# Mixture-of-experts stage: three unequal groups of token columns in place of four equal ones

## The diff under test

The 64 columns are cut into three groups of 28, 24 and 12, with 31, 27 and 15 tiles: 73 a layer in place of 76. A list is built in pieces of at most 16 columns (16 and 12 for the first group, 16 and 8 for the second, 12 for the last); the two pieces of the first group both come before the first tile, one after the other, in the same buffers. The one-hot tiles of the slot's number are 62, 54 and 30 wide by group in place of 38. The sums of the group before begin at the third tile of a group (fetch) and are spread over its tiles but the last: 28 columns over 24 tiles, then 24 over 12 tiles, two in each. In a tile with two sums, PE does the first `back` between `up` and `down`. 12 columns are left after the last tile. The fetch has 5 buffers (YG) in place of 3.

```diff
 SLOT = 256
-GROUPS_T = 4
-GROUP_N = NB // GROUPS_T
-GROUP_TILES = 2 * GROUP_N * P // SLOT + EXPERTS - 1
 SLOT_SUB = SLOT // P
-GROUP_COLS = GROUP_TILES * SLOT_SUB
-GROUP_SLOTS = GROUP_TILES * SLOT
+GROUP_SIZES = (28, 24, 12)
+GROUPS_T = len(GROUP_SIZES)
+GROUP_AT = [sum(GROUP_SIZES[:k]) for k in range(GROUPS_T + 1)]
+GROUP_TILES = [2 * n * P // SLOT + EXPERTS - 1 for n in GROUP_SIZES]
+TILE_AT = [sum(GROUP_TILES[:k]) for k in range(GROUPS_T + 1)]
+MOST = max(GROUP_TILES)
+LIST_N = 16
+LISTS = [(gr, a, min(a + LIST_N, n)) for gr, n in enumerate(GROUP_SIZES) for a in range(0, n, LIST_N)]
+FIRST_LISTS = sum(gr == 0 for gr, a, b in LISTS)
...
-        NT_ = GROUPS_T * GROUP_TILES
-        XG, WB, YG = 4, 3, 3
+        NT_ = TILE_AT[GROUPS_T]
+        XG, WB, YG = 4, 3, 5
...
-        IN, OUT = 4, GROUP_N // 4
+        IN, OUT, COLS = 4, LIST_N // 4, MOST * SLOT_SUB
...
-        lo1, hi1 = sb("lo1", [P, CH, OUT, P, IN], BF16), sb("hi1", [P, CH, OUT, GROUP_COLS, IN], BF16)
-        hi2 = sb("hi2", [P, CH, OUT, 2, GROUP_COLS, IN], BF16)
-        ids_f, ids = sb("ids_f", [P, GROUPS_T, GROUP_COLS]), sb("ids", [P, GROUPS_T, GROUP_COLS], I32)
+        lo1, hi1 = sb("lo1", [P, CH, OUT, P, IN], BF16), sb("hi1", [P, CH, OUT, COLS, IN], BF16)
+        hi2 = sb("hi2", [P, CH, OUT, 2, COLS, IN], BF16)
...
-        def fetch_of(t):
-            gr, j = divmod(t, GROUP_TILES)
-            return (gr - 1) * GROUP_N + j - 3 if gr > 0 and 3 <= j < 3 + GROUP_N else None
-
-        def sum_of(t):
-            return fetch_of(t - 1) if t > 0 else None
-        summed = [sum_of(t) for t in range(NT_) if sum_of(t) is not None]
-        fetched = [fetch_of(t) for t in range(NT_) if fetch_of(t) is not None]
-        late_sums, late_fetches = range(len(summed), NB), range(len(fetched), NB)
+        def place(t):
+            gr = sum(t >= at for at in TILE_AT[1:GROUPS_T])
+            return gr, t - TILE_AT[gr]
+
+        def group_of(c):
+            return sum(c >= at for at in GROUP_AT[1:GROUPS_T])
+
+        def width(gr):
+            return GROUP_TILES[gr] * SLOT_SUB
+
+
+
+        FIRST, RATE = 2, 2
+
+        def fetches(t):
+            gr, j = place(t)
+            n = GROUP_TILES[gr] - FIRST - 1
+            if gr == 0 or not 0 <= j - FIRST < n:
+                return range(0)
+            size, at = GROUP_SIZES[gr - 1], GROUP_AT[gr - 1]
+            spread_n = min(size, RATE * n)
+            return range(at + (j - FIRST) * spread_n // n, at + (j - FIRST + 1) * spread_n // n)
+
+        def sums(t):
+            return fetches(t - 1) if t > 0 else range(0)
+        in_time = [c for t in range(NT_) for c in fetches(t)]
+        late = range(len(in_time), NB)
+        assert in_time == list(range(len(in_time)))
...
-                    done = (c // GROUP_N + 1) * GROUP_TILES
-                    if c % GROUP_N == 0:
+                    gr = group_of(c)
+                    done = TILE_AT[gr + 1]
+                    if c == GROUP_AT[gr]:
                         pool.wait_ge(y_stored[0], 16 * ((done + 1) // 2))
                         pool.wait_ge(y_stored[1], 16 * (done // 2))
                     if c >= YG:
...
-                def list_of(gr):
-                    pe.wait_ge(one_s, CH * (gr + 1))
-                    pe.wait_ge(two_s, CH * 2 * (gr + 1))
-                    if gr > 0:
+                def list_of(p):
+                    gr, lo_, hi_ = LISTS[p]
+                    pe.wait_ge(one_s, CH * (p + 1))
+                    pe.wait_ge(two_s, CH * 2 * (p + 1))
+                    if gr > 0 and lo_ == 0:
                         pe.wait_ge(idf_s, gr)
-                    last = CH * GROUP_N - 1
                     for k in range(CH):
-                        for n in range(GROUP_N):
+                        for n in range(hi_ - lo_):
                             o, i = divmod(n, IN)
-                            at = k * GROUP_N + n
-                            mm = pe.matmul(bank[:, TURN, 0:2 * GROUP_COLS], lo1[:, k, o, :, i], hi2[:, k, o, :, :, i],
-                                           start=at == 0, stop=at == last)
+                            mm = pe.matmul(bank[:, TURN, 0:2 * width(gr)], lo1[:, k, o, :, i], hi2[:, k, o, :, 0:width(gr), i],
+                                           start=k == 0 and lo_ + n == 0, stop=k == CH - 1 and lo_ + n == GROUP_SIZES[gr] - 1)
                     mm.then_inc(listed, 1)
...
-                list_of(0)
+                for p in range(FIRST_LISTS):
+                    list_of(p)
                 turn(0)
                 turn(1)
                 pe.wait_ge(pos_s, 1)
                 up(0)
                 for t in range(NT_):
-                    if 0 < t < GROUPS_T:
-                        list_of(t)
-                    if t == GROUPS_T:
+                    if 0 < t <= len(LISTS) - FIRST_LISTS:
+                        list_of(FIRST_LISTS + t - 1)
+                    if t == TILE_AT[1]:
                         pe.wait_ge(idf_s, GROUPS_T)
                     if t + 2 < NT_:
                         turn(t + 2)
                     if t + 1 < NT_:
                         up(t + 1)
+                    for c in sums(t)[:-1]:
+                        back(c)
                     down(t)
-                    if sum_of(t) is not None:
-                        back(sum_of(t))
-                for c in late_sums:
+                    for c in sums(t)[-1:]:
+                        back(c)
+                for c in late:
...
-                def list_of(gr):
-
-
-                    here = slice(gr * GROUP_N, (gr + 1) * GROUP_N)
-                    if gr > 0:
-                        dve.wait_ge(listed, gr)
+                def list_of(p):
+
+
+                    gr, lo_, hi_ = LISTS[p]
+                    here, n, wide = slice(GROUP_AT[gr] + lo_, GROUP_AT[gr] + hi_), (hi_ - lo_) // IN, width(gr)
+                    if p > 0:
+                        dve.wait_ge(listed, p)
                     for k in range(CH):
-                        for part, (out, width) in enumerate(((lo1, P), (hi1, GROUP_COLS))):
-                            numbers = num_b[:, :, 0:width].to_broadcast([P, OUT, width, IN])
-                            fields = field_b[:, part, k, here].rearrange("p (g o e) -> p g o e", o=1, e=IN).to_broadcast([P, OUT, width, IN])
-                            dve.tensor_tensor(out[:, k], numbers, fields, ALU.is_equal).then_inc((one_s, idx_s)[part], 1)
-                    dve.wait_ge(idx_s, CH * (gr + 1))
+                        for part, (out, w_) in enumerate(((lo1, P), (hi1, wide))):
+                            numbers = num_b[:, :, 0:w_].to_broadcast([P, n, w_, IN])
+                            fields = field_b[:, part, k, here].rearrange("p (g o e) -> p g o e", o=1, e=IN).to_broadcast([P, n, w_, IN])
+                            dve.tensor_tensor(out[:, k, 0:n, 0:w_], numbers, fields, ALU.is_equal).then_inc((one_s, idx_s)[part], 1)
+                    dve.wait_ge(idx_s, CH * (p + 1))
                     for k in range(CH):
-                        dve.tensor_scalar(hi2[:, k, :, 0], hi1[:, k], part_f[:], None, ALU.mult).then_inc(two_s, 1)
-                        dve.tensor_tensor(hi2[:, k, :, 1], hi1[:, k], col_b[:].to_broadcast([P, OUT, GROUP_COLS, IN]), ALU.mult).then_inc(two_s, 1)
+                        dve.tensor_scalar(hi2[:, k, 0:n, 0, 0:wide], hi1[:, k, 0:n, 0:wide], part_f[:], None, ALU.mult).then_inc(two_s, 1)
+                        dve.tensor_tensor(hi2[:, k, 0:n, 1, 0:wide], hi1[:, k, 0:n, 0:wide], col_b[:, lo_ // IN:hi_ // IN].to_broadcast([P, n, wide, IN]), ALU.mult).then_inc(two_s, 1)
...
-                list_of(0)
+                for p in range(FIRST_LISTS):
+                    list_of(p)
                 dve.wait_ge(owner_s, EXPERTS + 2)
                 take_weights(0)
                 ids_of(0)
@@ -2107,18 +2139,22 @@
                 dve.tensor_reduce(gate_of[:], share[:], AX.X, ALU.add).then_inc(share_s, 1)
                 dve.wait_ge(share_s, 2 * CH + 1)
                 for t in range(NT_):
-                    if 0 < t + 1 < GROUPS_T:
-                        list_of(t + 1)
-                    if sum_of(t) is not None:
-                        weigh(sum_of(t))
+                    if FIRST_LISTS + t < len(LISTS):
+                        list_of(FIRST_LISTS + t)
+                    for c in sums(t):
+                        weigh(c)
+                    for c in sums(t)[:-1]:
+                        add_residual(c)
                     add_bias(t)
-                    if 0 < t < GROUPS_T:
-                        ids_of(t)
+                    if 0 < t <= len(LISTS) - FIRST_LISTS:
+                        gr, lo_, hi_ = LISTS[FIRST_LISTS + t - 1]
+                        if hi_ == GROUP_SIZES[gr]:
+                            ids_of(gr)
                     if t + WB < NT_:
                         take_weights(t + WB)
-                    if sum_of(t) is not None:
-                        add_residual(sum_of(t))
```

(70 more changed lines are left out.)

14 lines of the change are left out of this document (7 added, 7 removed).

## The computation

```python
topk_s, topk_i = jax.lax.top_k(scores, TOP_K)      # TOP_K = 2
w = jax.nn.softmax(topk_s, axis=-1)
out = jnp.zeros_like(x)
for ei in range(NUM_EXPERTS):                      # 4
    g = jnp.where(topk_i == ei, w, 0.0).sum(-1)
    hh = jax.nn.gelu(x @ W1[ei] + b1[ei], approximate=False)   # 256 -> 512
    out = out + g[..., None] * (hh @ W2[ei] + b2[ei])          # 512 -> 256
return out
```

## Where the time went without the edit

| quantity | value |
|---|---|
| median time of 3 runs | 5819.5 us |
| profiled execution, its own time | 5815.38 us |
| its span in the profile | 5813.8 us |
| PE busy | 4456.7 us (77%) |
| DVE busy | 4337.9 us (75%) |
| POOL busy | 3459.5 us (60%) |
| ACT busy | 2635.5 us (45%) |
| `up` matmuls (L1819), both layers | 2432, 555.0 us |
| `down` matmuls (L1830), both layers | 2432, 549.7 us |
| second layer's experts, 5400 to 5600 us | PE busy 200.00, POOL 97.29, DVE 90.06, ACT 59.50 us of 200; granted clock 1.00; DMA share 0.44 |
| second layer's experts, 5770 to 5814 us | PE busy 10.58, POOL 26.19, DVE 19.15 us of 44; granted clock 0.50; DMA share 0.49 |

### Profiler output for the unedited kernel

One profiled execution on the slowest core, in us unless ns is written; L12 is line 12 of the kernel. 1 busy time (PEld: TensorE's weight loads), 2 busy tenths in 40 slices (PEclk: granted clock), 3 DMA queues, 4 the chain that ended last, 5 costly groups with the idle time before them and its releaser, 6 DMA issues. The chain is left out here.

```text
span 5813.8 us, 62896 instructions
## 1 busy us (share of the span) xinstructions
PE 4456.7 (77%) x18614; PEld 2850.8 (49%) x18614; DVE 4337.9 (75%) x7043; ACT 2635.5 (45%) x4207; POOL 3459.5 (60%) x2267
## 2 busy tenths in 40 slices
PE   5788888888888888755767799935657377669997
PEld 2233333333333333335767688833544366658885
DVE  5988888888888889589877534456987988763444
ACT  5566666666666665354444232313316244423221
POOL 4888888888888889407885244420000588713444
PEclk7788888888888888886886899967878589769998
DMA  1111111111111111171000134441216300012444
GB/s 52 40 40 40 40 40 37 40 40 40 40 40 40 40 40 37 57 153 29 5 5 4 57 98 129 129 163 60 80 44 181 41 5 5 5 36 80 128 130 136
DMA packets 225608, 350.19 MB, mean 60 GB/s; under 512 B 80640, under 2 KB 130816, under 8 KB 222992
## 3 DMA queue, kind: packets, MB, share of 16 engines
q1 hardware_dynamic: 168976, 235.25, 13.8%
q0 software_dynamic: 56320, 111.36, 7.6%
HBM read 254.22 MB, written 92.27 MB: 60 GB/s over the span
## 5 line engine op out<-in xcount | busy, mean ns | idle before, releaser
L676 DVE TENSOR_TENSOR_SCAN mamba_hb<-mamba_dA,mamba_state,mamba_bank 128x512 f32<-128x512 f32 x1024 | 1255.0, 1267 | 71.4 <-ACT mamba_dA L560 17.0
L1581 PE MATMUL g_edges_near_sum<-g_edges_rhs,g_edges_lo 128*128 128x200 f32 (+10 forms) x2816 | 596.6, 373 | 261.9 <-DVE g_edges_rhs L1463 155.8
L258 POOL TENSOR_TENSOR mamba_hc_hi<-mamba_hb,mamba_c_ring 128x1024 f32<-128x1024 f32 x256 | 603.0, 2356 | 253.8 <-DVE mamba_hb L676 253.8
L672 DVE TENSOR_TENSOR mamba_bank<-mamba_dtu,mamba_bank 128x1024 f32<-128x1024 f32 x512 | 628.3, 1227 | 102.1 <-POOL mamba_dtu L243 30.9
L1581 PEld LDWEIGHTS g_edges_near_sum<-g_edges_rhs,g_edges_lo 128*128 128x128 f32 x2816 | 526.3, 244 | 285.2 <-issue 157.1
L560 ACT ACTIVATE mamba_dA<-mamba_dt,mamba_a_neg 128x512 f32<-128x512 f32 x1024 | 654.8, 711 | 4.1 <-POOL mamba_dt L238 3.0
L1751 POOL DMA_INDIRECT g_experts_xg<-g_rows,g_experts_ids x304 | 308.4, 1015 | 563.1 <-PE g_experts_bank L1808 437.5
L376 PE MATMUL mamba_bank<-mamba_hc_lo,mamba_ident 128*128 128x512 f32 x1024 | 588.6, 703 | 58.8 <-POOL mamba_hc_lo L254 58.8
L262 POOL TENSOR_TENSOR mamba_y_hi<-mamba_y_hi,mamba_hc_hi 128x1024 f32<-128x1024 f32 x256 | 601.6, 2350 | 20.2
L254 POOL TENSOR_TENSOR mamba_hc_lo<-mamba_hb,mamba_c_ring 128x1024 f32<-128x1024 f32 x256 | 602.1, 2352 | 4.0 <-DVE mamba_hb L676 4.0
L1819 PE MATMUL g_experts_bank<-g_experts_xs,g_experts_w 128*128 128x256 f32 x2432 | 555.0, 382 | 0.0
(11 more groups left out here) (383 smaller groups left out, 7733.9 us busy)
## 6 DMA issues: line engine op xcount, KB each, us to landing
mamba_c_ring<-mamba_c_rows SPq DMA_DIRECT2D x128, 512.0 KB, 3.6
g_slots<-g_experts_yo SPq DMA_DIRECT2D x152, 256.0 KB, 2.1
g_features_xt<-x SPq DMA_DIRECT2D x32, 512.0 KB, 4.1
g_features_ends<-in_L_ffn_edge_index SPq DMA_DIRECT2D x32, 512.0 KB, 3.7
g_rows<-g_features_by_token POOLq DMA_DIRECT2D x32, 512.0 KB, 4.0
g_experts_xt<-x SPq DMA_DIRECT2D x32, 512.0 KB, 5.1
kernels_mask<-in_L_conv_mask SPq DMA_DIRECT2D x12, 768.0 KB, 8.5
mamba_xt<-in_x SPq DMA_DIRECT2D x16, 512.0 KB, 3.7
```

The lines of the kernel that those rows point to most:

```text
L258: pool.tensor_tensor(hc_hi[:], hb[:, n % 2, HM:MB], c, ALU.mult).then_inc(hhi_s, 1)
L672: dve.tensor_tensor(bank[:, DBU:DBU + HM], dtu[:, b, HM * h:HM * h + HM], bcast(bank[:, B_BANK + n % 2], HM), ALU.mult).then_inc(dbu_s, 1)
L676: dve.tensor_tensor_scan(out=hb[:, n % 2, m], data0=dA[:, n % 2, m], data1=bank[:, DBU + m % 2], initial=state[:, b, n, m:m + 1], op0=ALU. ...
L1581: mm = pe.matmul(near_sum[:, j, h0 * TW:h1 * TW], lo[:, q % BUFS, j * P:(j + 1) * P], rhs[:, q % BUFS, h0:h1].rearrange("p n c -> p (n c)" ...
```

## Forecast, written ahead of the run

The prediction took PE as the limit; per layer -22.7 - 12 + 9.5 - 4 + 3 = -26.2 us, and with the experts run twice -52 us, giving 5767 us, range 5756 to 5783 us.

## On the chip

The edit saved 0.63% of the run time.

The changed kernel took 5784.86 us (median of 4 runs, 5782.84 to 5787.21) against 5819.72 us before (median of 4 runs); the ratio is 0.9937 with a 95% interval of 0.9925 to 0.995. That is 35 us less. The forecast was 5767 us with a range of 5756 to 5783 us: the direction was right, but the time lies 2 us above the range, and the gain is two thirds of the 52 us that were expected.

A forecast was written before the change was run, and what follows sets the result against it.

The forecast's parts named there:

- The tiles: Main stream of the experts: three tiles fewer a layer, 7.57 us each on PE's path, save 22.7 us a layer.
- The late columns: After the last tile: four fewer columns give 10 us a layer, five fetch buffers in place of three 2 us.
- The first list: Before the first tile: 28 columns with wider one-hot tiles in two pieces take about 17 us, 9.5 us more.
- The lists in the stream: Tiles carrying a list: 36 columns in place of 48, one piece without a wait for ids, 4 us less a layer.
- The tiles with two sums: Twelve tiles in the stream: four more sums and PE waiting a little for `weigh` cost 3 us a layer.
- The rival: Tiles with two sums, weighing moved first: fetched rows or DMA traffic limit, step stays 8.19 us, kernel 5785 us; no chance given.
- The forecast's own strongest danger: Twelve tiles with two sums: DMA share 0.65, PE stalls 5 us each, 60 us a layer, 5887 us; slower: 0.03.

## Review

### Why the prediction was wrong

What the main cause is. The gain of 35 us is that of three tiles and four late columns fewer in each of the two layers, 44 us and 19 us, less what the unequal groups cost: a first list of 28 columns that nothing else overlaps, 20 us, and tiles with two sums, 19 us, while cheaper lists in the stream give 7 us back (44.1 - 20.5 - 18.6 + 6.8 + 19.3 = 31.1; a wait ahead of the late columns that is 2.4 us shorter makes up nearly all of the rest of the 33.7 us in the trace). These prices are read from the traces of both layers. With groups of 24, 24 and 16, which have the fewer tiles but the old 16 late columns, the kernel took 5789.8 us; with 16, 16, 20 and 12, which have the fewer late columns but the old 76 tiles, 5808.4 us; before it took 5819.4 us.

The tiles: right. The forecast was that PE, busy all the time, sets the pace, so that three tiles fewer save 22.7 us a layer. The step without a sum is 7.35 us in both traces, so the three are worth 22.05 us. The 7.57 us of the forecast counted a sum with each tile, but the sums don't get fewer with the tiles.

The late columns: right for the columns, wrong for the buffers. Four fewer were to give 10 us a layer and five fetch buffers 2 us more. The late part fell by 9.6 us a layer; a column takes 2.47 us, before 2.49 us. POOL's issue of two fetches at 1.25 us sets it, and buffers don't change that. With the old groups of 16 in the new code, five buffers and all, the late columns were no faster (81.8 us for both layers, before 78.4). The wait ahead of them fell by 1.2 us a layer, of which 1.0 us is there with the old groups of 16 in the new code too; what in the new code does it was not tested.

The first list: right in kind, and nearly in size, partly by luck. It was forecast at 9.5 us more a layer; it is 10.2 us (17.5 against 7.25). The forecast named DVE's wait for PE between the two pieces but gave it no price: it went from 12.7 us by columns to 17 us by the width of the one-hot tiles. With buffers of its own for the second piece, and the same columns and widths, the wait of 4.0 us went, and the stretch took 13.4 us and the kernel 5773.0 us. So the wait is worth 4.1 us, and the width some 0.7 us beyond the 12.7 us by columns.

The lists in the stream: right. They were forecast to save 4 us a layer. The first steps of the second layer exceed 7.35 us by 11.0 us before (9.65, 11.04, 11.03, 8.68) and by 7.6 us after (10.57, 8.96, 10.16): 3.4 us.

The tiles with two sums: this step failed, the term that the forecast put at 3 us a layer for four more sums and for PE "waiting a little" for the weighing in twelve tiles; it measured 9.3 us. It is the largest miss: with 3 us a layer in its place the time would have been about 5772 us, well inside the range. The stream fell by 16.1 us a layer; with 22.05 us of tiles and 3.4 us of lists it would have fallen by 25.4, so the term is 9.3 us, the mean of both layers. There are sixteen such tiles a layer and not twelve: the middle group has four. A second sum takes PE 0.21 us, as expected (7.35 to 7.57 for the first). But on DVE a tile's work stands in the order bias, weight copies, residual, weighing. With one sum a tile PE asks for the weighed column only after `down`; with two it asks for the first already after `up`, about 4 us after the `yo` row, when DVE has not quite finished it. That cost 0.6 us in each of four single tiles (8.38 against 7.57 + 0.21), 0.35 to 0.4 us in nine of ten steps one behind another (8.12 to 8.20 against 7.78), and 1.9 us in the last tile (5.79 against 3.67 + 0.21): 7.8 us in the second layer. Nearly all of the rest is the transposes of the added sums, five more ahead of the last `yo` (52 in place of 47) at 0.21 us. The last tile but one, which has two sums but no weight copies ahead of the weighing, had no wait (7.35 against 7.13 + 0.21). With the weight copies moved behind the weighing, and nothing else changed, the step was 7.79 us and the kernel took 5773.3 us in place of 5784.9 us. The last tile kept its 1.9 us; there PE asks for the sum right after the `down` before it, as it has no `up` left. The rival, that the fetched rows or the DMA traffic hold the sums back, falls with it: the DMA share stayed at 0.60, the wait went. The forecast's own strongest danger, DMA at a share of 0.65 with waits of 5 us a tile, did not come: the share was 0.60 in these tiles, and the chain through such a tile holds no fetch.

In sum 26.2 us a layer were forecast, and the trace has 16.8 us; of the 9.4 us between them 6.3 are the tiles with two sums, 1.2 the late columns, 0.7 the list, 0.65 the price of a tile, 0.6 the lists in the stream. The range had allowed for 8 us a layer, and the time lies only 2 us above it: without the missed saving of the buffers, 1.2 us a layer, it would just have held. The term of the two sums was not worked out from DVE's rows.

The Trainium skill, "Perfetto Trace Analysis", section "Optimization Strategy" under "Identifying Performance Opportunities", advises to look for the gaps on the engine that sets the pace and to ask which semaphore ends them. The trace agrees: PE was 98% busy in the last group's tiles (56.02 us of 57.25), and its gaps, 0.2 us in a tile with two sums and 1.7 us in the last tile, led to DVE's weighing. The same page, section 'What "DMA-bound" means', names as one kind of bound the sequencer of the issuing engine, whose track is then full of DMA slices. The late columns agree in the main: POOL's fetches follow each other every 1.25 us, of which it is busy 0.95 us and not all, while the 16 DMA engines have a share of 0.48 (5742.5 to 5786 us).

What stays open: the old sizes in the new code had a median 6 us lower (ratio 0.999, interval up to 1.0), which the stages of the experts don't show. In every other run too the medians fell by 1 to 5 us more than the stages (34.9 against 33.7 us for the change itself, 29.6 against 24.6 us with groups of 24, 24 and 16). A part of the 35 us, at most some 6, may come from there.

### What to carry to other kernels

When work is doubled up in a step of the engine that sets the pace, write down for every engine that feeds it the order of its instructions and the moment at which each result is asked for: a helper that is only half busy (DVE 31.36 us of 57.25 in these tiles) can still be late, and moving an unhurried copy behind an urgent result gave back 11.6 us here. Larger groups save padding but make the work ahead of the first group longer, at full price, as nothing overlaps it: price both ends of the pipeline along with the middle. A stage paced by issuing transfers gets nothing from more buffers (here 2.47 us a column with five, 2.49 us with three).

### What was not expected of the hardware

PE's list matmuls (bf16, 128 x 128 weights each) cost by the columns, but in these traces the granted clock makes no difference to them. PE's timeline of the kernel before, second layer: 32 of them with 76 columns took 2.46 us (77 ns each) before the first tile and 2.47 us in the stream.

```profile
5166.92 2.46 PE L1797 MATMUL g_experts_bank<-g_experts_hi,g_experts_lo 128*128 128x76 bf16 x32 [12.55 <-DVE g_experts_hi L2049]
...
5192.30 2.47 PE L1797 MATMUL g_experts_bank<-g_experts_hi,g_experts_lo 128*128 128x76 bf16 x32
```

Windows of the same kernel around these two rows; the third number from the end is the granted clock, 0.50 (the 1.2 GHz level) in the first and 1.00 (2.4 GHz) in the second. PE had been idle for 12.55 us ahead of the first and was busy without a gap ahead of the second.

```profile
5166.00:5170.00 4.00, 2.46 (x32) 2.30 (x32) 2.76 (x10) 0.00 (x0) 0.00 (x0) 0.50 0.01 2
5192.30:5194.70 2.40, 2.40 (x34) 2.40 (x33) 1.45 (x3) 0.00 (x0) 0.00 (x0) 1.00 0.24 84
```

After the change 32 of them with 108 columns took 3.39 us (106 ns) at 1.00, 24 with 60 columns 1.55 us (65 ns) at 1.00, and 32 with 124 columns 3.82 us (119 ns) at 0.50. The `turn` transposes in fp32 do follow the clock: four took 1.11 us before the first tile and 0.60 us in the stream. Why the list matmuls don't was not tested. The windows show the weight loads busy for 2.30 of 2.46 us in the first stretch and for all 2.40 us in the second, so the loads, one for each matmul, are one candidate.
